# Expert slots in a region per expert, chosen chunk by chunk during the join, in a graph and mixture-of-experts kernel

## The diff under test

1. `slot_rows` gets a region of 49 tiles per expert (`REGION`), so that an expert's first slot is known before its tokens are counted; the table grows from 108 to 451 tiles, all of which are cleared: five per node tile in the second pass, four in the third. `slot_out` stays compact.
2. The chunks become 4, 5, 8, 10, 11, 11 tiles. DVE's decisions (`picks`) and slot numbers (`ranks`, with running counts in `base`) are made per chunk, two chunks behind the adds, inside the loop over chunks; PE has a rank step per chunk. PSUM banks: three instead of four for turned tiles, two for logits, one for ranks.
3. The expert rows are made by ACT (`expert_row`), one per tile behind the z rows. POOL makes none; it waits per chunk for `slots_set` and per tile for `xn_set`, and issues that chunk's scatters.
4. Behind the last chunk DVE forms, from the counts, the expert of each slot tile, its row in `slot_rows` (`tile_row_i`) and the compact slots (`out_slots`) for the gather back. SP reads `tile_row_i` before each load in `experts`.
5. The turned hidden rows of a node tile lie side by side in `feat` (`rows_of(feat, d)` instead of `feat_t`), and in `feed_forward` the buffer `reached` lies in `stage`.

```diff
-    CAP = MT * P
-    slot_rows = dram("slot_rows", [CAP + 2 * P, F])
-    slot_out = dram("slot_out", [CAP + 2 * P, F])
+    REGION = NT
+    DUMMY = (EXPERTS - 1) * REGION + MT
+    slot_rows = dram("slot_rows", [(DUMMY + 2) * P, F])
+    slot_out = dram("slot_out", [(MT + 2) * P, F])
...
                     with sp.Fori(0, NT) as j:
                         keep_limbs(1, j)
-                    for m in range(2 * NT, MT + 2):
-                        sp.dma_start(slot_rows[m * P:(m + 1) * P, :], zeros[:]).then_inc(zeros_out.h, 16)
+                        for m in range(5):
+                            clear(5 * j + m)
+                    for m in range(9 * NT, DUMMY + 2):
+                        clear(m)
...
                     with sp.Fori(0, NT) as j:
                         load_x(j)
-                        for m in range(2):
-                            sp.dma_start(slot_rows[bass.ds((2 * j + m) * P, P), :], zeros[:]).then_inc(zeros_out.h, 16)
+                        for m in range(4):
+                            clear(5 * NT + 4 * j + m)
...
-        CHUNKS = [(0, 10), (10, 20), (20, 30), (30, 40), (40, NT)]
-        AHEAD = 4
-        x_banks, z_banks = (ps[1], ps[2], ps[3], ps[7]), (ps[4], ps[5])
+        CHUNKS = [(0, 4), (4, 9), (9, 17), (17, 27), (27, 38), (38, NT)]
+        LAST = len(CHUNKS) - 1
+        AHEAD, XBANKS = 4, 3
+        x_banks, z_banks, logit_banks, rank_bank = (ps[1], ps[2], ps[3]), (ps[4], ps[5]), (ps[6], ps[0]), ps[7]
...
-                    g.wait_ge(x1_ready.h, NT)
                     for n, (lo, hi) in enumerate(CHUNKS):
-                        g.wait_ge(scale_ready.h, n + 1)
+                        g.wait_ge(slots_set.h, n + 1)
                         for d in range(lo, hi):
-                            g.tensor_scalar(feat[:, d, :], acc[:, d, :], mean[:, d:d + 1], root[:, 1, d:d + 1], ALU.subtract, ALU.mult).then_inc(xn_set.h, 1)
-                    g.wait_ge(xn_set.h, NT)
-                    g.wait_ge(slots_set.h, 1)
-                    for d in range(NT):
-                        for j in range(2):
-                            g.indirect_dma_start(slot_rows, bass.IndirectOffsetOnAxis(ap=slots[:, j, d:d + 1], axis=0), feat[:, d, :], None).then_inc(scattered.h, 16)
+                            g.wait_ge(xn_set.h, d + 1)
+                            for j in range(2):
+                                g.indirect_dma_start(slot_rows, bass.IndirectOffsetOnAxis(ap=slots[:, j, d:d + 1], axis=0), feat[:, d, :], None).then_inc(scattered.h, 16)
...
+                    def ranks(n):
+
+                        lo, hi = CHUNKS[n]
+                        many = hi - lo
+                        flat = many * EXPERTS
+                        inside = rank_bank[:, 0:flat].rearrange("p (d e) -> p d e", e=EXPERTS)
+                        in_tile = rank_bank[:, P:P + flat].rearrange("p (d e) -> p d e", e=EXPERTS)
+                        was, now = base[:, n % 2], base[:, 1 - n % 2]
+                        v.wait_ge(ranked.h, n + 1)
+                        for e in range(EXPERTS):
+                            v.tensor_tensor_scan(upto_run[:, e, lo:hi], ones[:, 0:many], in_tile[:, :, e], 0.0, ALU.mult, ALU.add)
+                        v.drain()
+                        v.tensor_tensor(now, was, upto_run[:, :, hi - 1], ALU.add)
...
+                        v.tensor_copy(slots[:, :, lo:hi], slot_f[:, :, lo:hi]).then_inc(slots_set.h, 1)
...
+                    for n in range(len(CHUNKS) + 2):
+                        lo, hi = CHUNKS[n] if n <= LAST else (0, 0)
                         for d in range(lo, hi):
                             add(d)
                             if d > lo:
                                 seen(d - 1)
                             if n > 0 and d == lo + 2:
                                 scales(n - 1)
...
+                            if n > 1 and d == lo + 4:
+                                picks(n - 2)
+                        if n <= LAST:
+                            seen(hi - 1)
+                            spreads(n)
+                        else:
+                            if n == LAST + 1:
+                                scales(LAST)
+                            picks(n - 2)
+                        if n > 1:
+                            ranks(n - 2)
...
+                    def expert_row(e):
+                        a.wait_ge(x1_ready.h, e + 1)
+                        a.activation(feat[:, e, :], acc[:, e, :], ACT.Identity, bias=offset[:, 1, e:e + 1], scale=root[:, 1, e:e + 1]).then_inc(xn_set.h, 1)
...
                         for e in range(lo + 1, hi):
                             z_row(e, n)
                             keep(e - 1)
+                            expert_row(e - 1)
                         keep(hi - 1)
+                        expert_row(hi - 1)
...
+                    for n in range(len(CHUNKS) + 2):
+                        lo, hi = CHUNKS[n] if n <= LAST else (0, 0)
+                        before = list(range(*CHUNKS[n - 1])) if 0 < n <= LAST + 1 else []
+                        late = before[:1]
...
                         for d in range(lo, hi):
                             turn_hidden(d, n)
+                            if n > 1 and d == lo:
+                                logit(lo_before - 1, n - 2)
                             if d - lo >= AHEAD - 1 and before:
                                 z_tile(before.pop(0))
+                            if n > 1 and d == min(lo + 7, hi - 1):
+                                rank(n - 2)
+                        if n > LAST:
+                            logit(CHUNKS[n - 2][1] - 1, n - 2)
+                            if n > LAST + 1:
+                                rank(n - 2)
                         for e in before:
                             z_tile(e)
...
+                        if n == LAST + 1:
+                            rank(n - 2)
...
                     def load(k, par):
-                        sp.dma_start(xt[:, par, :], slot_rows[bass.ds(k * P, P), :]).then_inc(xt_in[par].h, 16)
+                        row = in_registers(sp, tile_row_i[0:1, bass.ds(k, 1)], DUMMY * P)[0]
+                        sp.dma_start(xt[:, par, :], slot_rows[bass.ds(row, P), :]).then_inc(xt_in[par].h, 16)
```

More of the change, by code:

```diff
@@ new lines, in _ @@
+                    v.wait_ge(numbered.h, 1)
+                    v.tensor_copy(node[:], node_i[:])
+                    v.tensor_scalar(order[:], iota_f[:, 0:EXPERTS], -1.0, float(EXPERTS), ALU.mult, ALU.add)
+                    v.tensor_scalar(base[:, 0], iota_f[:, 0:EXPERTS], float(REGION * P), None, ALU.mult)
+                    v.tensor_scalar(base_at_first, iota_f[:, 0:EXPERTS], float(REGION * P), None, ALU.mult)
+                    v.drain()
+                    v.tensor_scalar(valid[:], node[:], float(N), None, ALU.is_lt)
@@ L1464, in _ @@
+                    v.tensor_scalar(spare[:], node[:], float((DUMMY - (NT - 1)) * P), None, ALU.add)
+                    v.drain()
+                    v.tensor_scalar(padding[:], valid[:], -1.0, 1.0, ALU.mult, ALU.add)
+                    v.drain()
+                    v.tensor_tensor(spare[:], spare[:], padding[:], ALU.mult)
+                    v.wait_ge(wr_in.h, 32)
+                    for n in range(len(CHUNKS) + 2):
+                        lo, hi = CHUNKS[n] if n <= LAST else (0, 0)
                         for d in range(lo, hi):
@@ new lines, in _ @@
+                            if n > 1 and d == lo + 4:
[9 more added lines that the diff above has]
+                            ranks(n - 2)
+                    totals, tiles, upto_e, left = (e8[:, j, :] for j in range(4))
@@ L1512, in _ @@
                     v.drain()
-                    v.tensor_tensor(spare[:], spare[:], offset[:], ALU.mult)
-                    v.wait_ge(ranked.h, 1)
-                    v.tensor_copy(tot, ps[1][:, 0:NT * EXPERTS].rearrange("p (d e) -> p d e", e=EXPERTS))
-                    v.drain()
-                    for e in range(EXPERTS):
-                        v.tensor_tensor_scan(run[:, :, e], ones[:, 0:NT], tot[:, :, e], 0.0, ALU.mult, ALU.add)
-                    v.drain()
-                    count, tiles, upto_e, begin = (e8[:, j, :] for j in range(4))
@@ L1522, in _ @@
-                    v.tensor_scalar(e8_i[:], run[:, NT - 1, :], float(P - 1), None, ALU.add)
-                    v.drain()
-                    v.tensor_tensor(run, run, tot, ALU.subtract)
                     v.tensor_scalar(e8_i[:], e8_i[:], 7, None, ALU.arith_shift_right)
@@ L1527, in _ @@
                     v.tensor_copy(tiles, e8_i[:])
-                    v.tensor_tensor(run, run, ps[0][:, 0:NT * EXPERTS].rearrange("p (d e) -> p d e", e=EXPERTS), ALU.add)
                     v.drain()
                     v.tensor_tensor_scan(upto_e, ones[:, 0:EXPERTS], tiles, 0.0, ALU.mult, ALU.add)
+                    v.tensor_scalar(left, tiles, -1.0, float(REGION), ALU.mult, ALU.add)
                     v.drain()
```

(34 more changed lines are left out.)

173 lines of the change are left out of this document (95 added, 78 removed).

## The program it belongs to

```
x = x + _L0_gnn_ref(_layernorm(x, axis=-1), edge_index, ...)
x = x + _L0_ffn_ref(_layernorm(x, axis=-1)[None], ...)[0]

# _L0_ffn_ref
logits = xt @ Wr + br
probs = jax.nn.softmax(logits, axis=-1)
top_p, top_idx = jax.lax.top_k(probs, TOP_K)          # TOP_K = 2
weights = top_p / top_p.sum(axis=-1, keepdims=True)
xn = (xt - mu) * jax.lax.rsqrt(var + LN_EPS)
xe = xn[None] * ln_g[:, None, :] + ln_b[:, None, :]   # per expert
h = gelu(einsum('end,edh->enh', xe, W1) + b1)
y = einsum('enh,ehd->end', h, W2) + b2
out = (weights[:, :, None] * sel).sum(axis=1)         # sel: the two chosen rows of y
```

## Where the time went without the edit

| | us |
|---|---|
| median of 3 runs (6295.75 to 6300.03) | 6299.55 |
| the profiled execution | 6301.27 |
| its span | 6299.5 |
| PE busy | 4579.4 (73%) |
| POOL busy | 3430.8 (54%) |
| DVE busy | 2997.3 (48%) |
| ACT busy | 2589.0 (41%) |

### Its profile

One profiled execution on the slowest core, in us unless ns is written; L12 is line 12 of the kernel. 1 busy time (PEld: TensorE's weight loads), 2 busy tenths in 40 slices (PEclk: granted clock), 3 DMA queues, 4 the chain that ended last, 5 costly groups with the idle time before them and its releaser, 6 DMA issues. The chain is left out here.

```text
span 6299.5 us, 101060 instructions
## 1 busy us (share of the span) xinstructions
PE 4579.4 (73%) x24677; PEld 3220.3 (51%) x24678; DVE 2997.3 (48%) x7245; ACT 2589.0 (41%) x6746; POOL 3430.8 (54%) x3598
## 2 busy tenths in 40 slices
PE   3077787876777776777777519999856777777899
PEld 2055555543443343444343519999734555555576
DVE  7444444444444443333333402222277778778534
ACT  5354444434344443444333304444434444444221
POOL 0077777767777777777777360000167777765000
PEclk6577777766666665666666559999977888888899
DMA  2377777766666666666666241111264443333101
GB/s 81 117 198 197 196 195 197 197 189 168 170 170 169 170 170 166 181 180 181 179 180 175 78 160 36 35 37 35 65 194 114 114 109 106 107 104 88 56 1 41
DMA packets 513131, 835.54 MB, mean 133 GB/s; under 512 B 207453, under 2 KB 357590, under 8 KB 512822
## 3 DMA queue, kind: packets, MB, share of 16 engines
q0 software_dynamic: 209424, 640.25, 37.8%
q1 hardware_dynamic: 303526, 193.44, 10.1%
HBM read 722.42 MB, written 110.95 MB: 132 GB/s over the span
## 5 line engine op out<-in xcount | busy, mean ns | idle before, releaser
L953 POOL DMA_INDIRECT rows<-node_limbs,psrc x2496 | 2367.7, 949 | 906.9 <-issue 551.5
L1217 PE MATMUL ps<-rows,hot 128*128 128x257 bf16 x7488 | 1623.1, 365 | 790.0 <-DMA rows<-node_limbs,psrc 618.7
L1012 DVE TENSOR_TENSOR shared<-shared,ps 128x257 f32 x2496 | 1056.5, 423 | 1636.2 <-PE ps L1217 1346.7
L1217 PEld LDWEIGHTS ps<-rows,hot 128*128 128x128 bf16 x7488 | 793.5, 123 | 1557.5 <-DVE shared L1012 738.9
L2144 POOL DMA_INDIRECT rows<-attn_table,psrc x832 | 796.4, 957 | 332.4 <-issue 225.8
L1130 ACT ACTIVATE away<-iota_f,pdl 128x128 f32<-128x128 f32 x2496 | 758.8, 386 | 45.9 <-PE ps L1217 45.9
L2449 PE MATMUL ps<-rows,hot 128*128 128x264 f32 x1664 | 591.8, 508 | 222.4 <-DVE rows L2245 180.4
L2449 PEld LDWEIGHTS ps<-rows,hot 128*128 128x128 f32 x1664 | 380.5, 245 | 352.3 <-issue 178.8
L1948 POOL DMA_INDIRECT y_rows<-slot_out,slots x98 | 95.9, 978 | 829.3 <-POOLq L1698 799.8
L2266 DVE TENSOR_TENSOR sums<-sums,ps 128x264 f32 x832 | 356.9, 429 | 115.7 <-PE ps L2449 48.1
L1815 PEld LDWEIGHTS ps<-feat 128*128 128x128 f32 x3392 | 397.5, 193 | 6.4 <-DVE feat L1746 1.0
(11 more groups left out here) (444 smaller groups left out, 5590.9 us busy)
## 6 DMA issues: line engine op xcount, KB each, us to landing
rows<-node_limbs,psrc POOLq DMA_INDIRECT x2496, 3.2
feat<-in_edge_attr_dram SPq DMA_DIRECT2D x832, 32.0 KB
node_limbs<-limbs SPq DMA_DIRECT2D x99, 196.0 KB, 3.7
slot_rows<-zeros SPq DMA_DIRECT2D x108, 128.0 KB, 3.3
feat<-slot_rows SPq DMA_DIRECT2D x106, 128.0 KB, 2.1
slot_out<-feat SPq DMA_DIRECT2D x106, 128.0 KB, 1.9
rows<-attn_table,psrc POOLq DMA_INDIRECT x832
node_limbs<-limbs SPq DMA_DIRECT2D x12, 784.0 KB, 3.6
```

The lines of the kernel that those rows point to most:

```text
L953: g.indirect_dma_start(rows[:, n % RING, :], None, tables[k % 2], bass.IndirectOffsetOnAxis(ap=psrc[:, n:n + 1], axis=0)).then_inc(row_sem ...
L1012: v.tensor_tensor(row, row, ps[banks(k, i)[h * G + b]][:, 0:F + 1], ALU.add).then_inc(added.h, 1)
L1217: mm = pe.matmul(ps[cycle[s]][:, 0:F + 1], hot[:, 2 * half + h, b, :], rows[:, s, m * LIMB:m * LIMB + F + 1], start=(m == 0), stop=(m == 2))
```

## Forecast, written ahead of the run

In `route` the path was join (78 us), POOL's rows (61), scatters (125) and 10.5 us to the next block. From 6301.3, 86 off for the stage and 1 added for SP's read gave 6216, on the median's scale 6215; range 6192 to 6260.

## On the chip

Change in run time: -1.5%.

The changed kernel takes 6205.22 us, median of 4 runs (6203.21 to 6205.95); the kernel before, on the same chip, 6299.79 (6295.75 to 6300.87). The ratio is 0.9851, 95% interval 0.9833 to 0.9868: 94.6 us faster. The forecast was 6215 with a range of 6192 to 6260. The profiled execution took 6204.82 us, its span 6203.0, against 6299.5 before.

What follows compares the result with a forecast made beforehand.

Steps and rivals of the forecast that it cites:

- The formula: In `route`, the last scatter ends at the latest of T(n), when chunk n's slots are set, plus 1.27 us per remaining scatter.
- The size of a chunk: Chunk period in the join, set by DVE: 21.8 us for 11 tiles, 20.2 for 10, 16 for 8.
- Rival B: DVE's chunks take longer, picks uncovered and ranks fully paid: eight more us in each of chunks 2 to 5, 6247; 13%.
- C: Rival: POOL never starves because chunks run faster than thought; scatters end at 3643, whole 6199 us; 12%.
- ACT: Expert rows by ScalarE: hidden while turns alternate, the bound at about 1.3 us per tile for 11 last z tiles, 1.5 us.
- Weights and DVE's tail: Behind the join: expert weights in by about 3640, DVE's tail ends near 3624, both hidden before the scatters end.
- The clears: Passes 2 and 3: 343 more stores of 128 KB cost 0, bounds 0 and 113 us, gathers keeping 1.25 us.
- Rival A: The clears slow the gathers in passes 2 and 3: 113 us paid if DMA limits, 6328; 5%, a part of it another 4%.
- The row number read by SP: Before each expert load, 106 reads: hidden inside the loop, on the path at the start; 1 us, bounds 0 and 4.
- rival F: SP late in the experts, 0.4 us x 106 and up: 6258; 3%.
- rival D: In `route`, DVE's small tensor_scalars hold up POOL's scatters through the shared ports: 14 us, 6229; 7%.
- the signs to look for: Profile after: scatters start near 3513, gaps of 10 us and more before second and third groups, end near 3660, gathers unchanged.

Runs made afterwards that it cites:

- the even chunks: Chunks of 7, 7, 7, 9, 10, 9 tiles instead of 4, 5, 8, 10, 11, 11 in the changed kernel: 6192.82 us, ratio 0.9835.
- the second profiles: Both kernels run once more without an edit: the changed kernel 6203.31 us, ratio 0.9848; the kernel before 6304.05 us, one execution.
- the kernel with POOL's rows: The changed kernel with the 49 normalised rows made by POOL again, a chunk ahead of the scatters, none by ScalarE: 6238.53 us, ratio 0.9905.

## Review

### Why the prediction was right, point by point

**What bounds the stage** (join, POOL's rows, scatters) was read rightly from the earlier trace rows. The two kernels that undo one half of the change each give the halves: 72.3 us for the issue by chunk, 32.5 us for the rows on ACT where the issue is by chunk. They don't add up to separate gains: whoever does only the rows and decisions gets 18.6.

**The formula** (end = latest of T(n) plus the scatters to come) held. The same candidate as in the prediction decides: T(3) = 3573.3 plus 64 x 1.275 = 81.6 gives 3654.9, and the measured end is 3655.1. T(n) is where a group starts, and for the last two, which found POOL busy, the end of the slots' cast on DVE (3593.0 and 3602.6):

| n | 0 | 1 | 2 | 3 | 4 | 5 |
|---|---|---|---|---|---|---|
| predicted | 3513 | 3533 | 3555 | 3577 | 3598 | 3608 |
| measured | 3513.1 | 3531.5 | 3552.3 | 3573.3 | 3593.0 | 3602.6 |

**The size of a chunk** was a little too large, by the same step each time. DVE's timeline after, a chunk of 10 tiles (the counterpart of the earlier trace rows):

```profile
3512.22 0.74 DVE L1433 TENSOR_TENSOR shared<-shared,ps 128x256 f32<-128x256 f32 x2
...
3517.27 0.42 DVE L1433 TENSOR_TENSOR shared<-shared,ps 128x256 f32<-128x256 f32 x1 [1.17 <-PE ps L1692]
...
3517.94 0.18 DVE L1486 TENSOR_TENSOR w<-ps,br 128x40 f32<-128x40 f32 x1
...
3521.24 0.20 DVE L1508 TENSOR_TENSOR w<-w 128x40 f32<-128x40 f32 x1
...
3526.12 0.42 DVE L1433 TENSOR_TENSOR shared<-shared,ps 128x256 f32<-128x256 f32 x1 [0.84 <-PE ps L1692]
...
3528.39 0.17 DVE L1454 TENSOR_SCALAR w<-x_spread 128x10 f32<-128x10 f32 x1
3528.68 0.65 DVE L1523 TENSOR_TENSOR_SCAN w<-ones,ps 128x5 f32<-128x5 f32 x8
...
3531.09 0.17 DVE L1544 CAST slots<-w 128x10 int32<-128x10 f32 x1
3531.17 0.74 DVE L1433 TENSOR_TENSOR shared<-shared,ps 128x256 f32<-128x256 f32 x2
```

First to fifth add 5.05 us (5.2 taken), to the last add 8.85 (five steps of 1.6 and 1 for the rank, 9.0), spreads 2.44 (2.45), ranks 2.6 to the next chunk's add (3.5). The period is 18.95 us where 20.2 was worked out, and 0.9 of the 1.2 us is the ranks. Their eight scans take 0.65 us, 0.08 each, under the 0.13 taken and even under its lower bound of 0.09. T(0) came as predicted, and the three chunks behind it (18.4, 20.8 and 21.0 us where 20.2, 21.8 and 21.8 were worked out) make T(3) 3.7 us early. Picks ran from 3517.94 to 3521.44, 3.5 us without an add among them, under PE's steps as argued: the adds that came late by it follow 0.67 us apart. Without that cover they cost the 3.9 us a chunk seen above. Rival B had the sign of this error wrong. C (POOL never starves) is what the even chunks come near to, by another division and not by faster chunks; its end of 3643 left out the candidate T(1) + 114.3 = 3647, so its time should have been about 4 us longer.

**ACT** did become the bound where only z tiles are left. Its timeline after (the counterpart of the earlier trace rows), one period and the last row:

```profile
3577.45 0.37 ACT L1665 ACTIVATE lhs<-ps 128x256 f32<-128x256 f32 x1
3577.71 0.59 ACT L1659 ACTIVATE feat<-shared,w 128x256 f32<-128x256 f32 x1
3578.20 0.59 ACT L1655 ACTIVATE w<-shared,w 128x256 f32<-128x256 f32 x1
3578.69 0.37 ACT L1665 ACTIVATE lhs<-ps 128x256 f32<-128x256 f32 x1
...
3588.60 0.59 ACT L1659 ACTIVATE feat<-shared,w 128x256 f32<-128x256 f32 x1
```

The period is 1.24 us (1.3 taken) and the last row ends at 3589.2 (3595 taken). T(3) early by 3.7 and eleven periods short by 0.06 explain 4.4 of these 5.8 us.

**The stage as a whole** was put at 86 us and gave 91: the last scatter ends 4.9 us before the 3660 of the forecast. T(3) is 3.7 of it and my rounding up of 3577 + 81.3 is 1.7, while the 64 scatters take 0.5 more than worked out. The 49 new waits for rows, for which I rounded up, cost nothing: by the scatters' line 9 of them waited for a row (`ACT feat`), 2.7 us in all, which is 0.3 each and so the usual gap.

**Weights and DVE's tail** were hidden as said. The loads start at 3589.3 and are done by 3630, against 3640 predicted and a last scatter that ends at 3655. Beside them the scatters keep 1.275 us at 414 GB/s and a share of 1.03, except for one that takes 1.83. DVE's tail ends at 3615.7, against 3624. With the even chunks the loads start at 3593.1 and the rate is down at 3636, 15 us before the last scatter ends: still hidden.

**The clears** cost nothing: the passes ran at 201 and 193 GB/s (204 and 193 predicted) in 1051 and 1040 us. Four times as many cost at most 5.5 us and six times as many 16, and these by SP's issue and not by the transfers. Rival A, 113 us by the transfers, was excluded rightly, for the reason given in the prediction: the pace is POOL's.

**The row number read by SP** was put at 1 us. From the end of the last scatter to the experts' first load there are 11.15 us after and 10.5 before: 0.65, and the same two distances in the second profiles to 0.1; the read may explain it but need not. Inside the loop it is hidden. The waits of SP and of PE there (total, times, longest), after, against the earlier trace rows:

```profile
SPq L234 <- PE ps L1888: 587.3, 103, 9.6
...
PE ps L1888 <- DMA feat<-slot_rows: 69.4, 1, 69.4
```

SP still waits 103 times for PE, 38 us less in all, so it has some 0.36 us of work more per load; PE waits for a load once, at the start. That is about rival F's 0.4 us a load, and it stays hidden, because SP's slack was 626 us.

**The rule against the change** (rival D, 14 us) is borne out in kind and not in size: a scatter beside copies on DVE takes 0.025 us more, and in the changed kernel its pace is 1.27 to 1.28 us with DVE busy or not. The argument started from a wrong premise, though: DVE and POOL did work together in this stage before. POOL's rows ran from 3559.97 on the earlier trace rows, and DVE's decisions beside them from 3579.77; new is only DVE's work beside the scatters.

**What was not foreseen** is the difference outside the stage, some 4 us in the attention. The sum had no term for it, so the forecast's distance of 10 us is half an error of the sum and half something that it doesn't hold. In the sum, 6215 became 6205: 5 us in the stage, about 0.4 by the register read, 4 outside. Of the signs to look for, one was off: gaps of 10 us and more before the second and third group; they are 8.45 and 8.33, for the same reason as the periods.

### What to carry to other kernels

Where a serial consumer (here POOL's issue, 98 x 1.275 us) waits for a producer's whole result, write the end as the latest of T(n) plus the work still to come, over the chunks: the same formula gives the gain of chunking (72 us), the price of a lost cover (16 us) and a better division (10 us). Taking work off a busy engine is worth only what then isn't waited for: 61 us of rows gave 18.6 us alone and 32.5 with the chunks. A queue that paces itself by its own issue can be given a neighbour's bytes, here up to a DMA share of 1.05. But look at the engine that issues those bytes: each added store took some 0.55 us of SP's time, and at the ends of the phases somebody waits for a transfer that stands behind them in SP's queue.

### What the runs showed of the hardware that I had not expected

**Gathers hold 1.25 us with the DMA engines full.** I expected the pace to give way once the share passed 0.98; a share of 1.05 at 366 GB/s left it as it was. The cost (16 us for 2205 added stores) stood almost wholly at the pass ends, in the time that SP takes to issue them.

**POOL's TENSOR_SCALARs slow small DVE operations.** In the kernel with POOL's rows, one row batch of POOL and DVE's small operations beside it:

```profile
3549.05 12.05 POOL L1425 TENSOR_SCALAR feat<-shared,x_mean,w 128x256 f32<-128x256 f32 x10
```

```profile
3552.82 0.42 DVE L1452 TENSOR_TENSOR x_tmp<-w 128x11 f32<-128x11 f32 x1
3553.16 0.63 DVE L1453 TENSOR_TENSOR x_mean<-w 128x11 f32<-128x11 f32 x1
...
3558.79 0.55 DVE L1553 CAST slots<-w 128x16 int32<-128x16 f32 x1
```

In the changed kernel the first of them is:

```profile
3568.60 0.18 DVE L1443 TENSOR_TENSOR x_tmp<-w 128x11 f32<-128x11 f32 x1
```

It could have been read before the change. In the kernel before, beside the same work of POOL, one of the `scales` operations takes 0.52 us, and its neighbours of the same size 0.18:

```profile
3566.05 0.52 DVE L1455 TENSOR_TENSOR w<-w 128x18 f32<-128x18 f32 x1
```

So the rows on ACT have a second use: DVE, which sets T(n), is undisturbed. The Trainium skill ("SBUF — State Buffer", section "Who interferes with whom") says that a DVE instruction with two inputs in SBUF contends with a GpSimd instruction that reads SBUF; the trace agrees, with 0.42 and 0.63 us in place of 0.18. The trace also says what it is worth here. With POOL's rows T(3) comes 4.3 us later after the start of the stage than in the changed kernel, but POOL is then too busy to notice: from its first scatter on it waits for slots once, 0.67 us before the second group. At most 0.4 of the 32.5 us go to this. The rest is POOL's own time: 48.5 us for the 40 rows behind the first scatter, less the 16.7 us of gaps that they fill.

**The reverse direction is nearly free here.** The same section of the Trainium skill says that a DVE copy that takes the shared port pair leaves a DMA issued from GpSimd waiting for its descriptors. Here 96 fp32 copies of 128x256, one every 0.44 us, moved the scatters beside them from 0.97 to 1.00 us in the instruction. Other sizes, and copies that leave DVE no pause, were not tried.
